# Weights multiplied into gathered rows, and one comparison for the places of six blocks, in a graph attention kernel

**Trace summary.** One profiled execution on the slowest core, in us unless ns is written; L12 is line 12 of the kernel. 1 busy time (PEld: TensorE's weight loads), 2 busy tenths in 40 slices (PEclk: granted clock), 3 DMA queues, 4 the chain that ended last, 5 costly groups with the idle time before them and its releaser, 6 DMA issues.

```text
span 986.6 us, 9299 instructions
## 1 busy us (share of the span) xinstructions
PE 401.5 (41%) x2364; PEld 372.2 (38%) x2364; DVE 780.1 (79%) x1683; ACT 495.4 (50%) x1345; POOL 646.7 (66%) x626
## 2 busy tenths in 40 slices
PE   1999798810666666767766763000000000000000
PEld 0978798800555565667755662000000000000000
DVE  7975969289898988988897865057399999999960
ACT  1421332200344444455454542124707999999998
POOL 4777887527777777777777700477778778778400
PEclk9995555555777777877776865555555555555555
DMA  5976348521432322323322310136583886886713
GB/s 193 359 252 238 122 139 282 140 73 39 173 67 59 73 63 64 69 61 68 66 67 61 62 37 19 29 102 220 169 301 89 291 294 241 291 284 251 239 70 139
DMA packets 88702, 144.33 MB, mean 146 GB/s; under 512 B 64220, under 2 KB 65295, under 8 KB 84706
## 3 DMA queue, kind: packets, MB, share of 16 engines
q1 hardware_dynamic: 61956, 85.44, 25.9%
q0 software_dynamic: 23088, 41.91, 15.4%
q10 hardware_dynamic: 3604, 16.38, 4.9%
HBM read 100.85 MB, written 46.03 MB: 149 GB/s over the span
## 4 chain that ended last, share of the span: by engine, by line
DVE 34%; POOL 20%; PE 19%; ACT 11%; issue 10%; DMA 5%; SPq 0%; ACTq 0%; DVEq 0%; POOLq 0%
POOL xs L637 13%; ACT xs L868 9%; PE psA L977 6%; DVE yard L1345 6%; POOL xs L683 6%; PE psG L909 5%; PE psG L988 4%; DVE prod L1189 3%; PE psA L921 3%; DVE elb L1192 3%; DVE yard L1366 2%; DVE st L1353 2%; DVE xs L1443 2%; DVE xs L1445 1%; DMA xs<-slot_rows,qidx 1%
## 5 line engine op out<-in xcount | busy, mean ns | idle before, releaser
L683 POOL DMA_INDIRECT xs<-in_x_dram,srcb x392 | 395.4, 1009 | 135.2 <-issue 125.6
L868 ACT ACTIVATE xs<-xs,arx 128x64 f32<-128x64 f32 (+1 forms) x784 | 262.6, 426 | 23.4 <-DVE arx L1459 23.4
L637 POOL DMA_INDIRECT xs<-slot_rows,qidx x196 | 225.2, 1149 | 64.6 <-issue 59.1
L977 PE MATMUL psA<-yard,xs 128*65 128x128 f32 x784 | 126.3, 320 | 26.8 <-DVE yard L1345 25.7
L977 PEld LDWEIGHTS psA<-yard,xs 128*65 128x65 f32 x784 | 108.6, 165 | 35.0 <-DVE yard L1345 31.7
L988 PE MATMUL psG<-w,yard 65*128 65x129 f32 x784 | 113.5, 301 | 0.0
L909 PEld LDWEIGHTS psG<-att,xs 128*128 128x128 f32 x480 | 108.0, 329 | 9.8 <-ACT xs L735 9.8
L1345 DVE TENSOR_SCALAR yard<-iota,lrb,wb 128x128 f32<-128x128 f32 x392 | 107.5, 364 | 0.5
L988 PEld LDWEIGHTS psG<-w,yard 65*128 65x128 f32 x784 | 107.5, 217 | 0.8
L909 PE MATMUL psG<-att,xs 128*128 128x2 f32 x480 | 101.7, 334 | 8.5 <-ACT xs L735 8.5
L735 ACT COPY xs<-psA 128x512 f32<-128x512 f32 x60 | 34.9, 587 | 97.2 <-PE psA L921 90.3
(11 more groups left out here) (246 smaller groups left out, 591.4 us busy)
## 6 DMA issues: line engine op xcount, KB each, us to landing
home<-in_x_dram SPq DMA_DIRECT2D x13, 1664.0 KB, 11.7
out_dram<-xs SPq DMA_DIRECT2D x13, 1664.0 KB, 6.9
xs<-in_x_dram ACTq DMA_DIRECT2D x17, 768.0 KB, 4.2
slot_rows<-yard SPq DMA_DIRECT2D x64, 192.0 KB
yard<-in_x_dram SPq DMA_DIRECT2D x12, 800.0 KB, 6.9
xs<-in_x_dram,srcb POOLq DMA_INDIRECT x392, 2.5
xs<-slot_rows,qidx POOLq DMA_INDIRECT x196, 4.5
attr_rows<-in_edge_attr_dram SPq DMA_DIRECT2D x1, 3125.0 KB, 13.9
```

Of the source, the lines that this page charges most:

```text
L637: gp.indirect_dma_start(to, None, table, bass.IndirectOffsetOnAxis(ap=numbers, axis=0)).then_inc(s, 16)
L683: gp.indirect_dma_start(xs[:, g % RING, 0:D], None, x[:, :], bass.IndirectOffsetOnAxis(ap=srcb[:, g:g + 1], axis=0)).then_inc(s_gs[c % GS] ...
L868: ins = A.activation(wt[i % WR][0:np_, j, :], wt[i % WR][0:np_, j, :], ACT.Identity, bias=fin[i % 2][0:np_, 2, j:j + 1], scale=fin[i % 2][ ...
L977: ins = T.matmul(psA[0:E1, u % 2, j * BK:(j + 1) * BK], xs[:, (k * EP + b0 + j) % RING, :], hotw[u % 4][:, j, :], start=True, stop=True)
```

**Starting point.**

| what | before |
|---|---|
| median time | 986.75 us |
| the profiled execution's own time | 988.56 us |
| its span | 986.6 us |
| VectorE (DVE) busy | 780.1 us, 79% |
| GpSimd (POOL) busy | 646.7 us, 66% |
| ScalarE (ACT) busy | 495.4 us, 50% |
| TensorE (PE) busy | 401.5 us, 41% |
| L1345, the weighted one-hots, on VectorE | 392 instructions, 107.5 us |
| L683, the gathers into the ring, on GpSimd | 392 instructions, 395.4 us |

**Computes.**

```python
x_t = x @ W2.T
er = (x * att_r).sum(-1)[dst]
el = ((concat([x[src], edge_attr]) @ W1.T) * att_l).sum(-1)
e = leaky_relu(er + el, 0.01)
ex = exp(e - segment_max(e, dst)[dst])
alpha = ex / segment_sum(ex, dst)[dst]
h = segment_sum(x_t[src] * alpha[:, None], dst)
out = layernorm(h + bias) * gamma + beta
result = layernorm(x + out)
```

**Change tried.** The product with the weights moves from the one-hot to the gathered rows: they are multiplied in place, and the weight itself is copied to their 65th column, which held a 1. The one-hots of a whole group then come from one comparison. They have two buffers of a group in place of four of a unit, in the same storage, and TensorE's sums of either unit wait for the whole group. Where the ring wraps within a group, the copy and the product are done in two parts.

```diff
-        hotw = [yard[:, b * 384:(b + 1) * 384].rearrange("p (j s) -> p j s", s=BK) for b in range(4)]
+        hotw = [yard[:, b * 768:(b + 1) * 768].rearrange("p (j s) -> p j s", s=BK) for b in range(2)]
...
-            def sums(u):
+            def sums(n, u):
                 k, b0, b1 = UNITS[u]
-                pe.wait_ge(s_l, u + 1)
+                pe.wait_ge(s_l, n + 1)
...
-                                   hotw[u % 4][:, j, :], start=True, stop=True)
+                                   hotw[n % 2][:, b0 + j - blocks_in(n)[1], :], start=True, stop=True)
...
-            V.memset(xs[:, :, D:E1], 1.0)
...
-            def places(u):
-                k, b0, b1 = UNITS[u]
-                if u >= 4:
-                    dve.wait_ge(s_mm1, u - 3)
-                for j in range(b1 - b0):
-                    g = k * EP + b0 + j
-                    ins = V.tensor_scalar(hotw[u % 4][:, j, :], iota[:, 0:BK], lrb[:, g:g + 1], wb[:, g:g + 1],
-                                          ALU.is_equal, ALU.mult)
+            def places(n):
+                k, b0, b1 = blocks_in(n)
+                a, z = k * EP + b0, k * EP + b1
+                if n >= 2:
+                    dve.wait_ge(s_mm1, units_in(n - 2)[-1] + 1)
+                V.tensor_tensor(hotw[n % 2][:, 0:z - a, :], iota[:, 0:BK].unsqueeze(1).broadcast_to([P, z - a, BK]),
+                                along(lrb[:, a:z], BK), ALU.is_equal)
+                turn = -(-a // RING) * RING
+                for a, z in ((a, turn), (turn, z)) if a < turn < z else ((a, z),):
+                    V.tensor_copy(ring(a, z)[:, :, D:E1], wb[:, a:z].unsqueeze(2))
+                    ins = V.tensor_tensor(ring(a, z)[:, :, 0:D], ring(a, z)[:, :, 0:D], along(wb[:, a:z]), ALU.mult)
                 ins.then_inc(s_l, 1)
...
-                    for u in units_in(n):
-                        places(u)
+                    places(n)
```

More of the change, by code:

```diff
@@ L996, in _ @@
                     for u in units_in(n):
-                        sums(u)
+                        sums(n, u)
                 if n:
```

**Forecast.** VectorE was taken to pace the block loop's calm stretches, TensorE after softmax rounds. About +3 us for the operations and up to +8 us for later release, half to two thirds of it kept, about +5, gave 992 us, range 983 to 1002.

**After the run.** Slower: a run takes 2.4% more time than it did.

The changed kernel takes 1009.9 us, the median of 4 runs (1006.54 to 1012.77), against 986.85 us in the same comparison: a ratio of 1.0238, 95% interval 1.0198 to 1.0278. It is 23 us slower, more than forecast and outside the range. The profiled execution took 1012.77 us, with a span of 1010.8 us.

The account below looks back on a forecast made before the run.

Parts of the forecast that it names:

- the gathers on GpSimd keep their own pace: Block loop, GpSimd: gathers were to keep their own pace and end before the loop does; no cost was put on them.
- Late release: After each of 14 softmax rounds, TensorE waits for all three operations, starting about 0.6 us later: up to +8 us.
- the prediction's 11 us: Block loop: about +3 us from the three operations and up to +8 us from TensorE's later release, before hiding.
- The three operations: VectorE, each group: comparison 0.90, column copy 0.16, product 0.51 us, together 1.57 against 1.53 us; about +3 us over 68 groups.
- The prediction's other case: VectorE, block loop: operations overlap better, 1.35 us a group, 12 us saved, kernel 981 us; chance of faster 0.19.

**Why the prediction was wrong.**

The prediction was 992 us, slower by some 5 us, because TensorE is released later; measured were 1009.9 us. The direction was right, by the smaller of two causes; the main cause was missed. Where the comparison does not hold the gathers (one of its inputs in PSUM), the changed kernel takes 989.4 us, inside the range of 983 to 1002 us.

- **Main cause, missed.** The prediction said that the gathers on GpSimd keep their own pace and end before the loop does. They still end before it, but they do not keep their pace. The issue of a gather that begins while VectorE runs an instruction with both inputs in SBUF is held until that instruction has ended, and the new comparison of 768 elements is such an instruction, 0.95 us long in every full group of six blocks. A gather that begins 0.16 us into it takes 1.61 us in place of 0.94. Such holds add 26.3 us to the gathers' issue; the last one is issued 25.9 us later (591.0 against 565.1 us), VectorE waits 24.2 us for rows in place of 0.8, and the loop ends 24.1 us later. With the same comparison reading one of its inputs from PSUM, all else in the loop equal, the kernel takes 989.4 us: 20.5 us of the 23 were this contention.

- The Trainium skill, page "SBUF — State Buffer", section "Who interferes with whom", says that a VectorE instruction with two SBUF inputs contends with a GpSimd instruction that reads SBUF, and that one with at most one SBUF input, outside the two-port modes, does not. The traces agree: 1.61 us with two inputs in SBUF, 0.94 us with one of them in PSUM. Which access of the gather's issue it is that waits, no run here shows.

- **What the rows allowed.** The sign was in the trace of before: the mean gather issue of 976 ns against 0.94 us undisturbed, with single ones of 1.23 to 1.39 us where VectorE ran its products of 512 elements with both inputs in SBUF (the scores, L1189):

```profile
411.69 1.28 DVE L1189 TENSOR_TENSOR prod<-xs,vrow 128x512 f32<-128x512 f32 x2
...
412.40 1.39 POOL L683 DMA_INDIRECT xs<-in_x_dram,srcb  x1 [0.30 <-issue]
```

The same trace had the other side too: the 26 gathers that met the product L1366, 384 elements with one input in PSUM, took 0.94 us. And the gathers had little lead: near 520 us the chain that ended last ran through a gather for a moment, with 0.8 us of VectorE waiting. The prediction took the late end of the loop (599.5 us, 34 us after the last gather) for slack; but the gathers bind where the scores of a round read their rows (in the changed kernel at four such reads, between 500 and 572 us), not at the end.

- **Late release: right, and near the size forecast.** The prediction said that TensorE would begin some 0.6 us later after each of 14 rounds, up to 8 us in all, part of it hidden. With the one-hots of the kernel before, and only the buffers and the release made those of a whole group, TensorE starts 1.69 us after the first one-hot instead of 1.06 us, and the kernel takes 993.2 us, 6.8 us more. (Half to two thirds of the prediction's 11 us would have been 5.5 to 7.3 us, not the 5 that it took; that changes little.) In the changed kernel, which has shorter operations, TensorE starts after 1.56 us; no run isolates what that costs there.

- **The three operations: sized too high.** The estimate was 1.57 us of VectorE for a group against 1.53 us, so no saving; it measured 1.40 us, and a group in a calm stretch comes every 3.16 us instead of 3.29. The terms of the sum were too large: in a row the comparison takes 0.86 us, the copy 0.08 us before the product starts, and the product 0.46 us, where 0.90, 0.16 and 0.51 us were put in; the copy had been priced by its length alone, the other two as they run in a row. The prediction's other case, a faster kernel at 1.35 us a group, named nearly this size, but its result did not come: the gathers decide, and VectorE's shorter work becomes waiting. With the contention gone it shows as about 4 us: 989.4 us with the comparison's input in PSUM against 993.2 us with the buffers and the release of the change alone.

Step by step from one kernel to the next: 6.8 us for the late release, 3.8 us back from the shorter operations, 20.5 us for the held gathers, from 986.4 to 1009.9 us. These steps add up by construction, so their sum proves nothing, and in another order their sizes could differ. VectorE's account in the two traces says more. Its idle time, the span less its busy time, grew by 31.6 us (238.1 against 206.5 us) and its work fell by 7.4 us, which makes the 24.2 us between the spans. Of the idle time 23.4 us are the waits for rows, and 8.7 us waits at the reduction of the norm for ScalarE (35.3 against 26.6 us). How much of these 8.7 us is the late release stays open: with the late release alone that wait grew by 4.6 us, and with the comparison's input in PSUM, where the release is as late, by 1.3 us.

**What to carry to other kernels.**

Before an instruction on VectorE is made longer or is given a second input in SBUF, look at what GpSimd issues meanwhile: the price falls on the gathers, and it is set by the length of the one instruction in flight, here 0.67 us for a gather that begins 0.16 us into a comparison of 0.95 us. One input in PSUM removed it here at no cost in VectorE's time (0.95 us either way); cutting the comparison in two removed about half (12.7 of the 23 us), though VectorE then took 1.02 us for it. And a producer that is "off the path" has slack only up to the first place where its data are waited for: compare its lead there, not at the end of the loop.

**What the runs showed of the hardware that was not expected.**

- The form of the one-hots before, a tensor_scalar with two per-partition scalars, all in SBUF, hardly holds gathers: the 72 that met it took 958 ns on average. The reductions of the norm, with one input, do not hold them either: the 24 gathers that met one in the kernel before took 944 ns.
- The hold nearly always lasts to the end of one instruction only; where another such instruction follows at once, the gather gets in between. With the comparison cut in two, 27 of 28 gathers that began within the first half were released at its end, and one was held through both. And the five gathers that began with the comparison, or up to 0.06 us ahead of it, were not held.
- Two engines with loops of their own fell into step: two gathers took exactly one group of VectorE, 3.16 us, so in calm stretches the hold fell on every second gather, and not at random.
